# First head pair's output products and elu inside the second attention pass, self loops behind the last batch norm

**Trace summary.** How to read it: one execution, slowest core, us unless ns; L and a number is a source line. 1 busy time by engine, 2 the same in 40 slices (tenths; PEclk the granted TensorE clock), 3 DMA queues, 4 the chain that set the end, 5 groups by cost and what they waited for, 6 DMA issues and landing times.

```text
span 909.1 us, 12760 instructions
## 1 busy us (share of the span) xinstructions
PE 881.3 (97%) x4998; PEld 682.1 (75%) x4998; DVE 597.4 (66%) x910; ACT 520.5 (57%) x408; POOL 72.7 (8%) x105
## 2 busy tenths in 40 slices
PE   8999999999999999999989999999999999989995
PEld 5799999999995533323368875688888888878884
DVE  2887778666669767765994326486878688765233
ACT  4889999999996689996747511010111101134530
POOL 1011121111100040000020000000000000000000
PEclk9999999999999999999989999999999999999998
DMA  5477775333341378886000000000000000000001
GB/s 208 169 283 285 283 275 226 146 138 138 138 175 57 140 247 310 285 288 211 1 1 1 0 1 1 0 1 1 1 1 0 1 1 1 1 0 1 24 24 46
DMA packets 17798, 93.35 MB, mean 103 GB/s; under 512 B 1888, under 2 KB 7008, under 8 KB 7136
## 3 DMA queue, kind: packets, MB, share of 16 engines
q1 hardware_dynamic: 16784, 90.58, 26.6%
q10 hardware_dynamic: 976, 2.24, 0.7%
HBM read 57.16 MB, written 35.65 MB: 102 GB/s over the span
## 4 chain that ended last, share of the span: by engine, by line
issue 48%; PE 35%; ACT 10%; DVE 5%; POOL 1%; DMA 0%; DVEq 0%; POOLq 0%; ACTq 0%
PE ps L1041 25%; PE ps L1075 3%; ACT big L408 2%; ACT x_now L414 2%; ACT x_now L408 2%; ACT big L414 2%; PE ps L994 2%; DVE big L672 1%; DVE bn_st L639 1%; PE ps L959 1%; PE ps L1003 1%; PE ps L938 1%; PE ps L1020 1%; DVE big L677 1%; DMA wbd_x<-in_wbd 0%
## 5 line engine op out<-in xcount | busy, mean ns | idle before, releaser
L1041 PEld LDWEIGHTS ps<-mov_s,big 128*128 128x128 f32 x2048 | 231.0, 192 | 5.6 <-DVE big L582 3.1
L1041 PE MATMUL ps<-mov_s,big 128*128 128x96 f32 x2048 | 234.0, 276 | 0.2
L582 DVE TENSOR_TENSOR big<-big,adj_t 128x1024 f32<-128x1024 f32 x128 | 149.5, 1227 | 58.9 <-ACT big L387 58.1
L531 ACT ACTIVATE f_all<-f_all 128x1024 f32<-128x1024 f32 x32 | 33.8, 1057 | 218.2 <-DVE f_all L878 216.5
L382 ACT ACTIVATE big<-f_all,f_half 128x2048 f32<-128x2048 f32 x64 | 124.8, 1992 | 7.2 <-PE ps L1041 6.6
L387 ACT ACTIVATE big<-big 128x2048 f32<-128x2048 f32 x64 | 118.4, 1898 | 0.0
L1263 PE MATMUL ps<-node_a,f_all 128*128 128x257 f32 x512 | 115.5, 383 | 2.5 <-ACT f_all L531 2.5
L1236 PE MATMUL ps<-big,node_b 128*128 128x256 f32 x512 | 111.8, 379 | 0.0
L1263 PEld LDWEIGHTS ps<-node_a,f_all 128*128 128x128 f32 x512 | 97.5, 192 | 17.1 <-issue 2.7
L1236 PEld LDWEIGHTS ps<-big,node_b 128*128 128x128 f32 x512 | 96.7, 190 | 12.9
L1161 PE MATMUL ps<-wide,big_r 128*128 128x512 f32 x384 | 103.2, 403 | 2.8 <-ACT wide L494 2.0
(11 more groups left out here) (140 smaller groups left out, 959.0 us busy)
## 6 DMA issues: line engine op xcount, KB each, us to landing
odd_heads<-big SPq DMA_DIRECT2D x32, 1024.0 KB, 3.9
node_a<-in_adjT SPq DMA_DIRECT2D x16, 1024.0 KB, 6.0
f_all<-odd_heads SPq DMA_DIRECT2D x16, 1024.0 KB, 4.8
big<-odd_heads SPq DMA_DIRECT2D x16, 1024.0 KB, 4.8
x_now<-in_xT SPq DMA_DIRECT2D x2, 1024.0 KB, 7.1
x_now<-in_x SPq DMA_DIRECT2D x1, 2048.0 KB, 8.4
out<-x_now SPq DMA_DIRECT2D x4, 512.0 KB, 2.9
w_all<-in_weights ACTq DMA_DIRECT2D x1, 1792.0 KB, 7.9
```

The costliest lines, as they stand in the source:

```text
L582: v.tensor_tensor(tile[:, :, o:o + N // 2], tile[:, :, o:o + N // 2], row[:, :, o:o + N // 2], ALU.mult).then_inc(mask_done, 1)
L1041: mm = pe.matmul(ps[:, HEAD_BANKS * (k % 2) + b // PER_BANK, o:o + MOVING], att_tile(k)[:, :, b * P:(b + 1) * P], mov_s[:, k, :], start=Fa ...
```

**Timings so far.**

| quantity | value |
|---|---|
| median of 3 runs (lowest to highest) | 910.33 us (909.91 to 911.04) |
| profiled execution: its time, its span | 910.91 us, 909.1 us |
| PE busy in the span | 881.3 us (97%) |
| DVE busy | 597.4 us (66%) |
| ACT busy | 520.5 us (57%) |
| mean granted TensorE clock | 0.991 |

**Reference program.**

```python
# L0: att is (4 heads, 2048, 2048), W is (4, 64, 64)
Xn = _batchnorm(Xc, enc_bn_gamma, enc_bn_beta)
emb = _mlp_block(Xn, enc_mlp_W, enc_mlp_b, enc_mlp_bn_gamma, enc_mlp_bn_beta)
Yh = emb.reshape(n, H, D).transpose(1, 0, 2)
Y = jnp.einsum('hij,hjd->hid', att, Yh)
Y = jnp.einsum('hnd,hed->hne', Y, W)
Yc = jax.nn.elu(Y.transpose(1, 0, 2).reshape(n, F))
out = _mlp_block(Yc, dec_mlp_W, ...)      # batchnorm(elu(Yc @ Wm.T + bm) + Yc)
...
x = _layernorm(x + L0(x, adj))
# L1
A_ = A + jnp.eye(n)
d_inv_sqrt = jax.lax.rsqrt(A_.sum(axis=1))
H_out = relu(A_ * d_inv_sqrt[:, None] * d_inv_sqrt[None, :] @ H_in @ W)
```

**Modification.** The four products of the first head pair (`head_outputs(0)`) stand ahead of step 21 of the pass in TensorE's queue. ScalarE takes their exp and relu behind its last tile of the pass, with `v0_s`, `wv0_s` and a part of `f1` as buffers, and VectorE joins them ahead of `take_pair(1)`. The joined values go into `yT` in place, which the decoder then reads instead of `feat_2`. The self loops stand in the decoder's batch norm, between the variance that GpSimd takes and the wait for GpSimd's answer.

```diff
+        early_elu = [[t[:, :, :].rearrange("p a b -> p (a b)") for t in (v0_s, wv0_s)],
+                     [f1[:, 1, k * CH:(k + 1) * CH] for k in range(2)]]
...
+        def elu_tmp(n, early_tmp):
+
+            return early_elu[n % 2] if early_tmp else (e_tmp[:, n % 2, :], r_tmp[:, n % 2, :])
...
-            def elu_parts(st, bias):
+            def elu_parts(st, bias, chunks=range(8), early_tmp=False):
 
                 nonlocal elu_n
-                for k in range(8):
+                for k in chunks:
                     b = par[:, bias, k % FB:k % FB + 1] if bias is not None else 0.0
                     act.wait_ge(full[st], k + 1)
                     if elu_n >= 2:
                         act.wait_ge(elu_free, elu_n - 1)
-                    act.activation(e_tmp[:, elu_n % 2, :], ps[:, k, :], ACT.Exp, bias=b).then_inc(elu_e, 1)
-                    act.activation(r_tmp[:, elu_n % 2, :], ps[:, k, :], ACT.Relu, bias=b).then_inc(kept[st], 1)
+                    if early_tmp and k == 1:
+                        act.wait_ge(step_done, STEPS - 3)
+                    e, r = elu_tmp(elu_n, early_tmp)
+                    act.activation(e, ps[:, k, :], ACT.Exp, bias=b).then_inc(elu_e, 1)
+                    act.activation(r, ps[:, k, :], ACT.Relu, bias=b).then_inc(kept[st], 1)
                     elu_n += 1
...
-            elu_parts("yw", None)
+            elu_parts("yw", None, range(NC), early_tmp=True)
+            elu_parts("yw", None, range(NC, 2 * NC))
             elu_parts("dec", BIAS_DEC)
...
-            def batchnorm(buf, gain, shift, ins):
+            def batchnorm(buf, gain, shift, ins, meanwhile=lambda: None):
...
                 pows += 1
+                meanwhile()
                 v.wait_ge(rstd_ready, pows)
...
-            def elu_join(st, dst, residual, measure=False, heads_first=False):
+            def elu_join(st, dst, residual, measure=False, heads_first=False, chunks=range(8), early_tmp=False):
 
                 nonlocal elu_n
-                for k in range(8):
+                for k in chunks:
                     c, i = divmod(k, NC) if heads_first else divmod(k, FB)[::-1]
                     cols = dst[:, c, i * CH:(i + 1) * CH]
+                    e, r = elu_tmp(elu_n, early_tmp)
                     v.wait_ge(elu_e, elu_n + 1)
                     v.wait_ge(kept[st], k + 1)
-                    v.scalar_tensor_tensor(cols, e_tmp[:, elu_n % 2, :], 1.0, r_tmp[:, elu_n % 2, :], ALU.min,
-                                           ALU.add).then_inc(elu_free, 1)
+                    v.scalar_tensor_tensor(cols, e, 1.0, r, ALU.min, ALU.add).then_inc(elu_free, 1)
...
+            elu_join("yw", yT, None, heads_first=True, chunks=range(NC), early_tmp=True)
             take_pair(1)
-            self_loops(ALU.add)
-            elu_join("yw", feat_2, None, heads_first=True)
-            last = elu_join("dec", feat_1, feat_2, measure=True)
-            batchnorm(feat_1, G_DEC, B_DEC, last)
+            elu_join("yw", yT, None, heads_first=True, chunks=range(NC, 2 * NC))
+            last = elu_join("dec", feat_1, yT, measure=True)
+            batchnorm(feat_1, G_DEC, B_DEC, last, meanwhile=lambda: self_loops(ALU.add))
...
+            def head_outputs(c):
+
+                for i in range(NC):
+                    pe.wait_ge(yT_kept, c * NC + i + 1)
+                    pe.matmul(ps[:, c * NC + i, :], wtbd_s[:, c, :], yT[:, c, i * CH:(i + 1) * CH],
+                              start=True, stop=True).then_inc(full["yw"], 1)
...
+                if u == NB + 5:
+                    head_outputs(0)
                 combine(u)
-            for c in range(FB):
-                for i in range(NC):
-                    pe.wait_ge(yT_kept, c * NC + i + 1)
-                    pe.matmul(ps[:, c * NC + i, :], wtbd_s[:, c, :], yT[:, c, i * CH:(i + 1) * CH],
-                              start=True, stop=True).then_inc(full["yw"], 1)
+            head_outputs(1)
...
-            feature_product("dec", W_DEC, feat_2, first=dec_ready)
+            feature_product("dec", W_DEC, yT, first=dec_ready)
```

**Effect.** The kernel needs nearly the same time, 0.31% less.

The changed kernel takes 907.28 us (median of 8 runs, 905.78 to 910.40) against 910.47 us (8 runs, 909.91 to 911.04): ratio 0.9969, 95% interval 0.9954 to 0.9984, which is a gain of 1.5 to 4.2 us. The profiled execution took 907.65 us with a span of 905.9 us.

What follows compares the result with a forecast made beforehand. ScalarE was taken to pace the second attention pass (7.39 us a pair of steps), with a serial tail behind it. Gain 4.8 - 1.2 - 0.5 = 3.1 us gave 907.2 us, range 905.6 to 909.2.

Steps and rivals of the forecast that it cites:

- The tail: Between second attention pass and decoder: only chunk 4's work remains, together 4.4 us; gross gain 4.8 us.
- the prediction's path: Tail before the decoder: scaled piece, two matmul records, exp and relu, join and minus one, hand-overs; 4.4 us.
- The price on the pass: Second attention pass: 3.5 us of early products, partly absorbed by five pairs, end it about 1.2 us later.
- the 0.5 us charged: Decoder's batch norm: 1.28 us of self loops in VectorE's 0.8 us wait for GpSimd's power cost 0.5 us more.
- way to no gain: Pass absorbs nothing (3.5 us), power waits for the self loops (1.3 us): gain 0, about 910.3 us.
- 3.1: Net gain in us between pass and decoder's batch norm: 4.8 - 1.2 - 0.5, the decoder behind keeping its pace.

**Why the prediction was right in the time, and which terms of its sum were off.**

**Main cause.** Four of the eight elu chunks left the serial tail between the second attention pass and the decoder. Each had cost VectorE about 1.06 us there; now VectorE joins them while TensorE ends the pass. The decoder starts 3.13 us earlier (437.63 to 434.50). With nothing but VectorE's early joins put back behind the second head pair's scaling it starts at 437.50, so this gain is gone: TensorE's 3.5 us of products, which stayed early in that run, bring nothing by themselves, though the joins can't be early without them. That run took 914.10 us; of the 5.8 us by which L0 ended later than in the changed kernel, 3.0 are the joins and 2.8 a lower clock in the decoder's first products.

**The tail was sized rightly.** The prediction built the new tail from one scaled piece, two matmul records, exp, relu, join and minus one: 4.4 us from the scaling to the decoder. The trace has 430.06 to 434.50, 4.44 us. What came last there was not the prediction's path, though: chunk 4 was joined at 434.30, and the decoder's first product stood in TensorE's queue directly behind the four products of the second head pair, which took from 430.80 to 434.50. The two paths end within 0.2 us of each other, so a shorter elu alone would gain about that much at most.

**The price on the pass was sized rightly, but one term was left out.** The prediction had the early products put TensorE 3.5 us behind, the pairs of steps left absorb about 0.5 us each, and the pass end 1.2 us later, with a stall of ScalarE of about 0.8 us in it. TensorE's lag fell from 3.24 to 1.18 us over four pairs, 0.5 us each, and the pass ended 1.16 us later (429.63 against 428.47), with a stall of 1.16 us. What it left out: that stall also holds up VectorE's last masks, and the early joins queue behind them, so VectorE came to the scaling at 430.06, another 0.43 us later.

**The self loops were sized too small.** The prediction charged 0.5 us, taking GpSimd's power to run beside them in its 0.70 us. Beside them it took 1.54 us, in the changed kernel and with the self loops moved alone, and 0.71 us with them back ahead of the elu of chunk 4. The price was 0.84 us, between the 0.5 us charged and the 1.3 us that the prediction named on its way to no gain (a power that waits until the self loops are through). A page of the Trainium skill bears on it, "SBUF — State Buffer", section "SBUF: two separate sides": VectorE and GpSimd share a pair of ports under an exclusive lock, which a VectorE operation with two SBUF inputs also takes against a GpSimd operation that reads SBUF, and the other then waits for the whole instruction. The trace agrees in part: the self loops run from 454.19 to 455.48, and the power that was due 0.70 us after 454.36 ended at 455.89. That is after the self loops, but only by 0.41 us, so some 0.3 us of the 0.70 it takes alone must have run ahead of their end. No run here tells the lock from another cause of the delay.

**So the stage gave 2.3 us, not 3.1.** 9.16 us of old tail less 4.44 us of new, less 1.59 us by which the scaling starts later than the old pass ended (1.16 and 0.43), less 0.84 us in the batch norm is 2.29 us; the trace has 2.34 us at the transposes behind L0, and with the clock at its upper level on both sides the spans differ by 2.0 us.

**The rest of the measured 3.2 us is, by the profiles, the granted clock.** The prediction had no term for it, so its 907.2 us came close to the measured 907.28 us partly by luck: two terms were short by 0.43 and 0.34 us, and the clock gave about as much back. From the transposes that end L0 to the end of the span the kernel before took 448.7 us and the changed one 447.8. Three profiles without a stretch at the lower clock in L1's first product and at 780 to 830 us took 445.8 us: both kernels with products of zeros put into two of TensorE's waits in L1, and the changed kernel with the self loops back in their old place and nothing filled. So the clock cost the kernel before 2.9 us and the changed one 2.0. The 0.9 us between them arise in L1's first product: TensorE runs there at 1.2 GHz for some 6.8 us in the kernel before, behind waits of 2.02 and 0.74 us, and for some 3.4 us in the changed one, behind 2.03 and 0.99 us. About 1.6 us of the cost lie in a second such stretch at 800 to 815 us and are the same in both. The medians show it less exactly: with the zeros the kernel before gains 2.2 us and the changed one 0.8, and the gap between them shrinks from 3.2 to 1.5 us, where the profiles have 2.0. The unfilled executions follow the clock as well. The changed kernel's spans go from 904.0 us at a mean clock of 0.998 to 908.6 at 0.989, and at one and the same 0.991 two of it take 907.1 and 907.4 us, while twelve of the kernel before have a median of 908.75.

**The moved self loops bring next to nothing.** Moved alone they let L0 end 0.37 us earlier. With the early elu in place, putting them back ahead of the elu of chunk 4 made the stage 0.35 us shorter by the traces, and the time the same within its spread (907.75 us). In that place most of their 1.28 us is free: VectorE waits 0.61 us for ScalarE there anyway, and TensorE's own products hold the decoder for 0.2 us more. Behind the batch norm they slow the power that ends the wait.

**What stays open.** Why the clock falls in one execution of the same kernel and not in another isn't shown: with the self loops back in their old place, the same waits of 2.03 and 0.99 us left it at 1.0. Nor is it shown why the filled kernels kept full clock also at 780 to 830 us, where nothing was filled and the profiles of the kernel before and the changed one have 0.97. Whether the change itself makes the lower clock rarer, or the eight executions merely fell so, isn't shown either.

**What to carry to other kernels.**

Look behind a pipelined stage for the engine that works off a serial queue, and move that queue's items into the stage; moving the items of another engine alone gave nothing here. Price an item that is moved into a wait by what it does to the instruction that is waited for, and not only by the length of the wait: here VectorE's self loops stretched GpSimd's power from 0.70 to 1.54 us. Where two kernels differ by a few tenths of a per cent, compare starts of the same instruction behind the changed stage, and the granted clock window by window, before the medians are explained by the change alone.

**What was unexpected of the hardware.**

GpSimd's power on a 128x2 tile grew from 0.70 to 1.54 us while VectorE added two bf16 tensors for 1.28 us.

With the early joins put back into the tail, a wait of TensorE of 3.49 us ahead of the decoder, against 2.12 us in the kernel before, was followed by products at a granted clock of 0.5: 6.41 us for eight records instead of 3.64 us. The shorter wait was followed by full clock.

Twelve products of zeros, about 3 us of TensorE time in waits that were there anyway, made the kernel before 2.2 us faster. Of the 2.9 us between the two profiles, 1.2 lie in the product whose waits were filled; the rest lies further on, for the most part at 800 to 815 us, where no zeros were put.
